# A graph layer that counts edges with one-hot matmuls: one-hots of codes stored chunk by chunk, with the field value multiplied in

**Profiler page.** How to read it: one execution, slowest core, us unless ns; L and a number is a source line. 1 busy time by engine, 2 the same in 40 slices (tenths; PEclk the granted TensorE clock), 3 DMA queues, 4 the chain that set the end, 5 groups by cost and what they waited for, 6 DMA issues and landing times. The chain is left out here.

```text
span 1084.8 us, 24685 instructions
## 1 busy us (share of the span) xinstructions
PE 916.0 (84%) x8790; PEld 703.2 (65%) x8790; DVE 666.7 (61%) x2150; ACT 532.5 (49%) x535; POOL 661.2 (61%) x652
## 2 busy tenths in 40 slices
PE   2136889898888989989989996497999999999994
PEld 1113656576665666757766674375788888888883
DVE  5998777885867768878778778567421222222214
ACT  6911524454243452445360732943566667666631
POOL 2068777777777667767764000777777777676600
PEclk9997899998899999989999898698999999999997
DMA  6354867778677686888686330322268777685511
GB/s 163 121 158 132 244 182 226 216 216 220 188 212 225 174 230 184 243 238 239 198 237 182 102 113 25 112 73 73 71 165 234 198 209 213 170 231 174 163 47 35
DMA packets 230510, 185.33 MB, mean 171 GB/s; under 512 B 18994, under 2 KB 206962, under 8 KB 230388
## 3 DMA queue, kind: packets, MB, share of 16 engines
q1 hardware_dynamic: 206702, 138.54, 43.7%
q0 software_dynamic: 20480, 41.98, 15.0%
q10 hardware_dynamic: 3206, 3.20, 1.1%
HBM read 143.88 MB, written 39.77 MB: 169 GB/s over the span
## 5 line engine op out<-in xcount | busy, mean ns | idle before, releaser
L830 POOL DMA_INDIRECT rows_space<-h_rows,idx x640 | 653.7, 1021 | 372.9 <-issue 188.3
L1564 PE MATMUL p_all<-x_space,space 128*128 128x256 bf16 x4500 | 579.2, 278 | 21.0 <-ACT x_space L945 12.7
L1564 PEld LDWEIGHTS p_all<-x_space,space 128*128 128x128 bf16 x4500 | 450.8, 101 | 115.1 <-issue 17.3
L945 ACT ACTIVATE x_space<-space 128x2176 bf16<-128x2176 uint8 x180 | 349.6, 1976 | 40.3 <-PE p_all L1564 25.9
L1214 DVE TENSOR_TENSOR space<-space,p_all 128x238 f32 x516 | 204.1, 396 | 127.3 <-PE p_all L1496 117.3
L1496 PE MATMUL p_all<-hot_space 128*128 128x238 bf16 x516 | 192.0, 376 | 95.4 <-DVE hot_space L1191 51.4
L928 ACT ACTIVATE u_sb<-p_all 128x257 f32<-128x257 f32 (+2 forms) x89 | 28.2, 317 | 270.3 <-PE p_all L1509 257.4
L1496 PEld LDWEIGHTS p_all<-hot_space 128*128 128x128 bf16 x516 | 58.6, 114 | 142.4 <-issue 71.3
L1509 PE MATMUL p_all<-rows_space,hot_space 128*32 128x129 f32 (+1 forms) x2844 | 116.4, 300 | 1.1 <-issue 0.5
L1290 DVE SCALAR_TENSOR_TENSOR y<-p_all,met,mean 128x128 f32<-128x128 f32 x100 | 30.3, 343 | 139.2 <-ACT mean L968 139.0
L1509 PEld LDWEIGHTS p_all<-rows_space,hot_space 128*32 128x32 f32 x2844 | 79.6, 118 | 34.8 <-issue 33.2
(11 more groups left out here) (143 smaller groups left out, 542.4 us busy)
## 6 DMA issues: line engine op xcount, KB each, us to landing
rows_space<-in_edge_attr SPq DMA_DIRECT2D x260, 192.0 KB
count_units<-space SPq DMA_DIRECT2D x24, 1088.0 KB, 9.4
space<-count_units SPq DMA_DIRECT2D x24, 1088.0 KB
rows_space<-h_rows,idx POOLq DMA_INDIRECT x640
h_in<-h_rows SPq DMA_DIRECT2D x50, 128.0 KB
e_in<-e_sums SPq DMA_DIRECT2D x50, 128.0 KB
h_rows<-x_space SPq DMA_DIRECT2D x5, 640.0 KB, 3.3
e_sums<-acc SPq DMA_DIRECT2D x25, 128.0 KB, 3.7
```

The costliest lines, as they stand in the source:

```text
L830: pool.indirect_dma_start(out=to[:, q, :], out_offset=None, in_=h_dram[layer][:, :], in_offset=bass.IndirectOffsetOnAxis(ap=idx[:, s, q:q ...
L945: act.activation(piece_sb[:, n % PIECES, 0:g, half * UNIT_C:(half + 1) * UNIT_C], packed_u8[:, 0:g, at:at + UNIT_C, r], ACT.Copy).then_inc ...
L1564: ins = nc.tensor.matmul(p_prod[mg % 2], h_parts[:, part, GT * r + g, :], piece_sb[:, n % PIECES, g, :], start=(r == 0 and i == 0), stop=( ...
```

**Old kernel.**

| what | value |
|---|---|
| median of 3 runs | 1087.54 us (1085.68 to 1090.0) |
| the profiled execution's own time, and its span | 1086.75 us, 1084.8 us |
| TensorE / VectorE / ScalarE / GpSimd busy over the span | 84% / 61% / 49% / 61% |
| 100 to 200 us: TensorE, VectorE busy; granted clock | 88.83 us, 75.62 us; 0.89 |
| 350 to 500 us: TensorE, VectorE busy; granted clock | 134.99 us, 115.29 us; 0.95 |
| 500 to 650 us: TensorE, VectorE busy; granted clock | 141.53 us, 117.52 us; 0.97 |
| 650 to 700 us: TensorE, VectorE busy; granted clock | 26.15 us, 33.09 us; 0.74 |
| 850 to 1000 us: TensorE, VectorE busy; granted clock | 150.00 us, 33.25 us; 1.00 |
| 100 to 640 us: the counts' addition (line 1214) waited for the counting matmul (line 1496) | 87.8 us, 123 times |
| 100 to 640 us: the counting matmul waited for the multiply of line 1191; for the addition | 26.4 us; 24.5 us |

**Task.**

```python
h = jnp.maximum(_layernorm(x, axis=-1), 0.0)
def _layer(h, edge_feats, src, dst, deg, iso, Wn, Ws, Wi, num_nodes):
    msg = (h[src] + edge_feats) @ Wn.T
    agg = jax.ops.segment_sum(msg, dst, num_segments=num_nodes)
    agg = agg / jnp.maximum(deg, 1.0)[:, None]
    self_msg = jnp.where(iso[:, None], h @ Wi.T, h @ Ws.T)
    x = agg + self_msg
    return jnp.where(x >= 0, x, RRELU_SLOPE * x)
...
x = x + (both layers of h, edge_attr_128)
```

**Change tried.** The one-hot of codes is laid out one chunk behind the other instead of interleaved, and is made by one operation for each chunk: compare with that chunk's code, multiply by its field value. Both scalars come from tables that are now fp32. The multiply into the one-hot of lanes and its semaphore are gone; the one-hot of lanes stays interleaved and is still made four chunks at a time. The semaphore for finished one-hots counts chunks, and a chunk's one-hot of codes may be overwritten as soon as that chunk of two batches before has been counted. The ring offsets are computed for 516 chunks instead of 792.

```diff
-        code_tab = sb("code_tab", [P, NC], bf16)
-        val_tab = sb("val_tab", [P, NC], bf16)
-        c_off = sb("c_off", [1, CHUNKS * GROUPS], i32)
+        code_tab = sb("code_tab", [P, NC])
+        val_tab = sb("val_tab", [P, NC])
+        c_off = sb("c_off", [1, NC], i32)
...
-        iota_code = sb("iota_code", [P, CODES, HB], bf16)
+        iota_code = sb("iota_code", [P, CODES], bf16)
...
         code_hot = [hot_space[:, 2 * LANE_W + i * CODE_W:2 * LANE_W + (i + 1) * CODE_W].bitcast(bf16).rearrange(
-            "p (l k) -> p l k", k=HB) for i in range(2)]
+            "p (k l) -> p k l", k=HB) for i in range(2)]
...
-            link(dve.tensor_copy(s_loi[:, :].rearrange("o (s q) -> o q s", q=CHUNKS), s_lo[:, :, :]))
+            link(dve.tensor_copy(s_loi[:, :].rearrange("o (s q) -> o q s", q=CHUNKS), s_lo[:, :, 0:DENSE[1]]))
...
             def hots(batch, step):
 
                 c, i = chunk_of(HB * batch), batch % 2
+                at_least(dve, k_cnt, HB * (batch - 2) + (HB if step == 0 else step + 1))
                 if step == 0:
-                    at_least(dve, k_cnt, HB * (batch - 1))
                     dve.tensor_tensor(lane_hot[i][:, :, :], iota_lane[:, :, :],
                                       lane_tab[:, c:c + HB].unsqueeze(1).broadcast_to([P, P, HB]),
-                                      ALU.is_equal).then_inc(k_lane, 1)
-                elif step < 3:
-                    at = slice((step - 1) * CODES // 2, step * CODES // 2)
-                    dve.tensor_tensor(code_hot[i][:, at, :], iota_code[:, at, :],
-                                      code_tab[:, c:c + HB].unsqueeze(1).broadcast_to([P, CODES // 2, HB]),
                                       ALU.is_equal)
-                else:
-                    dve.wait_ge(k_lane, batch + 1)
-                    dve.tensor_tensor(lane_hot[i][:, :, :], lane_hot[i][:, :, :],
-                                      val_tab[:, c:c + HB].unsqueeze(1).broadcast_to([P, P, HB]),
-                                      ALU.mult).then_inc(k_hot, 1)
+                dve.tensor_scalar(code_hot[i][:, step, :], iota_code[:, :], code_tab[:, c + step:c + step + 1],
+                                  val_tab[:, c + step:c + step + 1], ALU.is_equal, ALU.mult).then_inc(k_hot, 1)
...
             def chunk(c):
-                pe.wait_ge(k_hot, c // HB + 1)
+                pe.wait_ge(k_hot, c + 1)
                 at_least(pe, k_add, c - 1)
                 i, k = c // HB % 2, c % HB
-                nc.tensor.matmul(p_cnt[c % 2], lane_hot[i][:, :, k], code_hot[i][:, :, k], start=True, stop=True
+                nc.tensor.matmul(p_cnt[c % 2], lane_hot[i][:, :, k], code_hot[i][:, k, :], start=True, stop=True
                                  ).then_inc(k_cnt, 1)
```

More of the change, by code:

```diff
@@ L409, in gnn_program @@
         s_lo = hot_space[0:1, 0:LO].rearrange("o (q s) -> o q s", q=CHUNKS)
-        s_loi = hot_space[0:1, LO:2 * LO].bitcast(i32)
-        s_off = hot_space[0:1, 2 * LO:3 * LO].bitcast(i32)
+        s_loi = hot_space[0:1, LO:LO + NC].bitcast(i32)
+        s_off = hot_space[0:1, 2 * LO:2 * LO + NC].bitcast(i32)
         place = [sb(f"place{i}", [P, WIN]) for i in range(3)]
@@ L505, in gnn_program @@
         s_mark = sem("s_mark")
-        k_lane = sem("k_lane")
         k_hot = sem("k_hot")
@@ L820, in _ @@
                       allow_small_or_imprecise_dtypes=True)
-            pool.iota(iota_code[:, :, :], pattern=[[1, CODES], [0, HB]], base=0, channel_multiplier=0,
+            pool.iota(iota_code[:, :], pattern=[[1, CODES]], base=0, channel_multiplier=0,
                       allow_small_or_imprecise_dtypes=True).then_inc(s_const, 1)
```

**After the run.** Faster: a run takes 2.9% less time than it did.

The changed kernel takes 1056.02 us (median of 4 runs, 1054.42 to 1057.18) against 1087.86 us before: 31.8 us less, a ratio of 0.9706 with a 95% interval of 0.9682 to 0.9731. The profiled execution took 1057.18 us.

A forecast was written before the change was run, and what follows sets the result against it. TensorE, 88% to 94% busy, was taken to pace the counting. 70% of 46 us, plus shorter waits and the start, made 32 + 4 + 1 = 37 us less: 1050 us, range 1030 to 1076 us.

The forecast's parts named there:

- the stride of the moving operand: Counting matmul's read of the one-hot of codes, 8 bytes between columns: contiguous gives back 0.09 us a chunk, 46 us of TensorE.
- The doubt that this stride might keep part of the matmul's excess: Counting matmul: the stationary one-hot keeps its stride, so part of the excess may stay; no size given.
- what the stride gives at the end: Counting loop's run time: 70% of the 46 us of TensorE taken as reaching it, 32 us.
- The first factor: TensorE time saved in the counting: 0.09 us on each of 516 chunks, 46 us.
- the 70%: Share of the 46 us taken to reach the time, the rest being a coupled loop with VectorE's additions, transfers and gather.
- The release chunk by chunk: TensorE's waits for the multiply, 51.4 us over the run, are loosened; 4 us of shorter waits.
- VectorE's extra work: One-hots on VectorE: four operations, 1.36 us, replace 1.19 us for four chunks; at most 22 us more.
- the slack that the prediction counted on: VectorE in the counting: busy 76%, most idle time ending with the counting matmul, so extra work has room.
- The feared way to a slower kernel: New VectorE operation at about 0.46 us, 84 us more, makes VectorE the pacer: about 1105 us; slower given 0.07.
- The start: Shorter ring offsets and the smaller iota at the kernel's start save about 1 us.

**Why the prediction was right, and which of its sizes were off.**

The change made the kernel 31.8 us faster (1087.86 to 1056.02 us, ratio 0.9706, interval 0.9682 to 0.9731), inside the forecast of 1030 to 1076 us; the likeliest case had been 1050 us, 37 us less.

**The main cause is the stride of the moving operand.** The counting matmul used to read its 238 bf16 columns 8 bytes apart, since the one-hots of four chunks lay interleaved; the change puts them side by side. Its median fell from 372 to 266 ns. With the contiguous read alone put into the kernel before, all waits and all other instructions kept (it then counts with other ones and zeros), the time fell from 1087.65 to 1065.16 us. With the strided read put back into the changed kernel, against a twin that reads contiguously and has the same waits and the same VectorE work, it rose from 1062.83 to 1085.54 us. Both give some 22.6 us, 71% of the gain. The prediction had read this from the trace: 0.37 us for 238 strided columns beside 0.28 us for 256 contiguous ones, and a next start 0.19 us later instead of 0.11 us.

The Trainium skill ("SBUF — State Buffer", in "Door 1: The DMA port swizzle", the note on cachelines of 16 bytes) says that two hits on a line keep full bandwidth, and so that a bf16 read can stride by up to 8 elements for free. This case's trace does not agree: a stride of 4 elements, two hits a line, cost 106 ns at the median on a matmul of 238 columns, and the measurement decides. Only where the granted clock was 0.50 (1.2 GHz) was the stride nearly free: 386 ns strided and 374 ns contiguous. The stationary one-hot keeps the same stride; its weight load stayed at 113 to 114 ns, beside 100 ns for contiguous ones of the same shape. The doubt that this stride might keep part of the matmul's excess was not borne out: the next matmul now starts 0.10 us behind it, and 0.11 us behind contiguous ones of 256 columns.

**The term that was mis-sized is what the stride gives at the end: 32 us forecast, 22.5 us measured.** The prediction saved 0.09 us on each of 516 chunks, 46 us of TensorE, and let 70% of it through. The first factor was the further off. With the contiguous read alone put into the kernel before, TensorE's busy time fell by 33.4 us, and between the two twins by 38.8 us. The chunks that run at the lower clock gain next to nothing: in the changed kernel 86 of the 516 counting matmuls last 350 ns or more, as they do where the granted clock was 0.50, and the other 430, at 0.09 us of spacing, make 39 us. The share that came through, 22.5 of 33.4 us and 22.7 of 38.8 us, is 67% and 58%, somewhat under the 70%. (By the sum of the matmuls' lengths, 516 x 88 ns = 45 us, it would be 50%, but matmuls overlap.)

Why the rest did not come through is only in part shown. TensorE does hold time still: with the matmul halved to 119 columns, 25 us shorter in all, the changed kernel fell by another 10.5 us, to 1045.5 us, give or take 5 us. Transfers hold some too: with 43 MB of edge loads left out, the changed kernel took 1043.2 us, 12.8 us less, and VectorE's waits for the blocks' sums to be stored and loaded again fell from 21.8 to 9.2 us between 200 and 640 us. But the kernel before had 17.4 us of these waits, so what the change itself added to them is 4.4 us; the same bytes then crowd into less time (DMA engines 77% busy before, 82% after, from 200 to 350 us). A rival that no run separated is TensorE's clock: its mean was 0.933 to 0.939 in the four runs of the changed kernel and 0.934 to 0.953 in thirteen of the kernel before. The runs of one kernel point both ways on what that costs: the kernel with the strided read put back took 1091.5 us at 0.937 and 1082.3 us at 0.946, the kernel before 1088.1 us at 0.934 and 1087.9 us at 0.953. So the split of that rest stays open.

**The release chunk by chunk was undersized.** The prediction gave 4 us to shorter waits. With the waits of the changed kernel set back to whole batches it took 1062.8 us, so the release gives 6.8 us, give or take 3 us; idle time ahead of the counting matmul shrinks by 6.5 us with it (108.8 to 102.3 us). TensorE's waits that are put down to the one-hots fell by far more, from 53.5 to 13.2 us, but most of that came back as waits for VectorE's addition (54.0 to 88.2 us). That this is the first chunk of a batch no longer hanging on a step made one tick earlier is how the code reads; it was not isolated further.

**VectorE's side: the length was right, the cost was not.** The prediction put the new compare-and-multiply at 0.34 us and from that VectorE's extra work at 22 us at most. The length came out at 0.346 us, and the lengths of the one-hots add up to 24.5 us more, slightly above that bound. But VectorE's busy time grew by 3.6 us only (666.7 to 670.3 us), as the next instruction starts 0.25 us behind the new operation and started 0.32 us behind the old compare. So the change hardly asked for the slack that the prediction counted on. The slack is real all the same: with the compares for the lanes left out, 39.4 us less busy time, the changed kernel fell by 4.6 us only, to 1051.4 us, at the edge of what could be told apart. By that rate 3.6 us would cost less than half a microsecond, which is an estimate. The feared way to a slower kernel, the new operation at 0.46 us and VectorE as the pacer, did not come. The Trainium skill ("VectorE: DVE Perf Modes", "The perf-mode tier table") gives a tensor-scalar operation on bf16 in SBUF twice the rate of one on fp32. No gain of that kind is visible at this size: 0.346 us lies close to the line through the fp32 forms of 160 elements (0.319 us) and 516 elements (0.421 us). The comparison is loose, as the first of these takes one scalar from a table, the second constants only, and the new operation two scalars from tables.

**The start** gave about what was said, 1 us: the ring offsets for 516 instead of 792 elements take 2.1 us instead of 2.9 us.

The gain can be split along these kernels: 22.5 us for the stride, 6.8 us for the release, and 1065.2 - 1062.8 = 2.4 us for the start and the rearranged one-hots together, 31.7 us. That the parts add up says nothing, since each is the difference of two neighbours in one row of kernels; and the 2.4 us are not clear of the noise, as the intervals of those two ratios (0.9775 to 0.9808, 0.9761 to 0.9794) overlap.

**What to carry to other kernels.**

When one matmul is longer than another with as many columns of the same type, look at the access pattern of its moving side before its size: a buffer interleaved to suit VectorE's broadcast can cost TensorE more than it saves VectorE. Do not count on all that TensorE saves: in this loop, where several in-order engines wait on each other, 58% to 67% of the saved busy time came through although TensorE was 88% to 94% busy. Price a replaced instruction by how soon the next one starts, or by the engine's busy time, and not by its length: lengths said 24.5 us more for VectorE, busy time 3.6 us. A relieved engine that only waits longer (VectorE, 39 us less busy for 4.6 us of time) was not the limit, whatever its waits named.

**What the runs showed of the hardware.**

- A moving operand of bf16 with 8 bytes from column to column costs 372 ns for 128 x 238 at the median, a contiguous one 266 ns: 106 ns more, whichever instructions wrote the buffer (five kernels with contiguous reads of 238 columns show 265 or 266 ns, two kernels with strided ones 372 ns).
- Where the granted clock was 0.50 the two reads were nearly alike, 386 ns strided (9 matmuls) and 374 ns contiguous (20 matmuls).
- VectorE starts the next instruction before the last one's length is over: 0.25 us behind a compare-and-multiply of 238 elements that lasts 0.34 us, 0.32 us behind a compare of 476 elements that lasts 0.39 us.
- Halving the columns of the contiguous matmul, 238 to 119, took 49 ns off its 266: 0.41 ns a column.
- The stationary side, with the same 8 bytes of stride, loads in 113 ns at the median in both kernels.
- Less DMA traffic shortened waits for transfers that were not cut: with 43 MB fewer of edge rows, VectorE's waits for quite other transfers, of 128 KB each, fell from 21.8 to 9.2 us between 200 and 640 us.
